# Ten shared-expert token tiles moved into the attention steps, six left over the dispatch, block fills issued by SyncE

## The chip, the cores and the metric

The kernel runs on one core of one Trainium2 chip. The metric is device time in microseconds; lower is better. Engines are named as in the profile: PE is TensorE (PEld its weight loads), DVE is VectorE, ACT is ScalarE, POOL is GpSimd, SP is SyncE.

## The reference

The input is x, 16 sequences of 128 tokens with 256 features, and a context of the same 16 x 128 tokens with 64 features. Two residual layers follow each other.

```python
x = x + attention(layernorm(x), ctx, ctx)       # 32 query heads, 8 key/value heads, head size 8
x = x + moe(layernorm(x))                       # on 2048 tokens of 256 features

scores = softmax(x2d @ wg_router.T)             # 32 experts
topk_w, topk_idx = top_k(scores, 6)             # weights made to sum to 1
xe = tokens placed in (expert, position) slots  # at most 768 slots for an expert, by order of arrival
ye = (silu(xe @ w_gate) * (xe @ w_up)) @ w_down # per expert, inner size 176
sh = (silu(x2d @ ws_gate) * (x2d @ ws_up)) @ ws_down   # shared expert, inner size 352
return sum over the 6 slots of topk_w * ye + sh
```

All arithmetic is in fp32; the attention's products are built from bf16 pieces of the fp32 operands.

## The kernel before, in words

**Attention steps.** One step handles one sequence of 128 tokens, a *token tile*. The steps run from -3 to 17 and are software pipelined: in step b TensorE does the key scores of tile b+1 (for the row maxima), the exponentiated scores and value products of tile b, the layer norm's transposes and router logits of tile b-1, and the positions of tile b-2 in the experts' regions. Within a step TensorE loops over the 8 key/value heads (`kv`). Steps 2 to 13 are the body of a loop over pairs of steps, the others are written out. A step begins on TensorE with the transposes of the row maxima (L765) and the value products of the second half of the heads of the tile before (`pv`, L849); two of the eight PSUM banks (`OB`, `OB + 1`) take the two halves. At `kv` 5 it transposes the normalised rows (L811), at `kv` 6 it multiplies them by the router (L823). The transposed rows, `n2T`, are also written to HBM by SyncE (L308).

**Scatter.** GpSimd, in step b, writes the 128 rows of tile b-2 with their weights six times, once per chosen expert, into `slot_rows` in HBM with indirect DMAs (L404), each 128 rows. The row buffer `rb` has two halves; ScalarE (L563) may write the half again when the six DMAs have landed (`pair_st`). GpSimd's order in a step is: statistics of the second norm, splitting the keys, values, statistics of the first norm, scatter.

**Shared stage.** The shared expert is treated as two more experts of inner size 176, so that its 16 token tiles make 32 half tiles. For each, TensorE transposes h (L698), does gate and up with the tokens stationary and 352 weight columns moving (L669), and the down product (L711, L713). ScalarE does Silu (L520), VectorE the product (L890). SyncE reads `n2T` back from HBM (L268) and writes the result to `acc1` (L326). Between these half tiles lie the matmuls and the VectorE chain that build the list of expert tiles (`tile_list`, L679 to L686 and L895 to L952).

**Fills.** An expert's last block of 128 rows must have no stale rows after its tokens. When the counts are known (L898), GpSimd writes 128 idle rows behind each of the 32 experts' tokens by indirect DMA (L484). SyncE then waits for the tables, scatters and fills (L342 to L347) and loads the first four expert tiles (L336), each from an address that it reads from a table in SBUF.

**Expert stage.** 128 expert tiles run the same three products with the expert's weights, preceded by a transpose of the rows (L651, L871), and GpSimd adds each result into `out` or `acc1` in HBM (L475). Four DMAs add `acc1` to `out` at the end (L506).

The order on every engine is the order in which its program is written; nothing is reordered by a planner. SyncE's queue in a step is: store x2, load x for the residual, three loads of expert weights, load x, load context, store `n2T`.

Of the kernel before, what the change touches and what calls it, by code (L numbers as in the profile page):

```python
# [32 lines left out]
P = 128  # L33
# [14 lines left out]
NSHARED = 2  # L48
NE2 = NEXP + NSHARED
SH_TILES = NSHARED * B  # L50
# [16 lines left out]
def build(nc, x, ctx, wrT, wgu, wdn0, wdn1, out):  # L67
# [5 lines left out]
    with es:  # L73
# [6 lines left out]

        wgu_s = sb("wgu_s", [P, NE2, 2, GU])
        wdn0_s = sb("wdn0_s", [P, NE2, D])
        wdn1_s = sb("wdn1_s", [P, NE2, D])
# [35 lines left out]
        sg = prx[:, 2 * D:2 * D + 2 * FF].rearrange("p (u d) -> p u d", u=2)  # L119
        st1 = sb("st1", [P, 6])  # L120
# [12 lines left out]
        n2T = hh[:, 1, :].rearrange("p (c t) -> p c t", c=2)  # L133
        x2 = sb("x2", [P, D])
# [21 lines left out]
        gone = qsf[:, 2 * MOE_TILES:3 * MOE_TILES].bitcast(U32)  # L156
        ixa = sb("ixa", [P, 8], U32)
# [11 lines left out]
        cum, ntl, cc, le, lec, one, onc, csl, flu = [OT[:, i * NEXP:(i + 1) * NEXP] for i in range(9)]  # L169
        fill = flu.bitcast(U32)  # L170
        nvb = OT[:, 9 * NEXP:9 * NEXP + P]
# [3 lines left out]
        SM, SE, CQ, OB, DB = 0, 2, 4, 5, 7  # L175

        XB, LB, GB, HB, YB = 0, 1, 2, 4, 6
# [9 lines left out]
        ixa_ready wj_ready x_tr xT_ready gu sg_ready h_ready h_tr hT_ready dn y_ready  # L187
# [6 lines left out]
        xs_in = [sem(f"xs_in{i}") for i in range(2)]  # L194
# [4 lines left out]
        fill_st = [sem(f"fill_st{i}") for i in range(4)]  # L199
# [30 lines left out]
        AHEAD = 4  # L230

        def tiles(eng, tile, first=0):


            for shared, count in ((True, SH_TILES), (False, MOE_TILES)):
                for r in range(first if shared else 0, 8):
                    tile(r, 0, r, shared)
                with eng.Fori(1, count // 8 - 1) as m:
                    for r in range(8):
                        tile(8 * m + r, m, r, shared)  # L240
                for r in range(8):
                    tile(count - 8 + r, count // 8 - 1, r, shared)

        def later(i, m, r, shared, k):

            if isinstance(i, int):
                if shared and i + k >= SH_TILES:
                    i, shared = i + k - SH_TILES, False
                else:
                    i = i + k  # L250
                return (i, i // 8, i % 8, shared) if i < MOE_TILES else None
# [899 lines left out]
```

## Time and profile before

| | us |
|---|---|
| median of 3 runs | 724.75 |
| lowest and highest | 721.3, 732.48 |
| profiled execution | 726.07 |
| its span, first to last instruction | 724.2 |
| mean granted TensorE clock of the span | 0.928 |

The span is the time between the first and the last instruction of the profiled execution; its own time is 1.9 us longer. Busy shares count an engine's instructions and not its waits. An fp32 matmul is recorded as two instructions; an fp32 transpose as one. A matmul's recorded duration includes its way through the array, so that consecutive ones overlap: the distance of their starts is what each costs.

### The profile page before, as it was taken

To read this page: it belongs to the slowest core of one execution; us is meant where nothing else is said; L and a number is where in the kernel's file an instruction comes from. 1 tells how busy PE (TensorE), PEld (TensorE's weight loads), DVE (VectorE), ACT (ScalarE), POOL (GpSimd) and SP (SyncE) were. 2 spreads that over 40 slices of the span, in tenths; PEclk is the share of its full clock that TensorE was granted. 3 is DMA by queue.
4 is the path that set the end of the run, shared out by engine and by line. 5 is a ranking of instruction groups with operands and counts; after the bars stand their busy time and mean duration, and the time that the engine had idled before them with its cause. 6 is when DMAs were issued, how large, how long until landed. Compare 5 with 4: busy or idle time off the path is not lost.

```text
span 724.2 us, 15658 instructions
## 1 busy us (share of the span) xinstructions
PE 640.2 (88%) x3559; PEld 402.0 (56%) x3560; DVE 310.8 (43%) x1118; ACT 350.8 (48%) x802; POOL 401.0 (55%) x521
## 2 busy tenths in 40 slices
PE   3888878787886878899999999999999999999990
PEld 2443434343333425566677666776676776666760
DVE  4578756585856642211133333333333333333320
ACT  4687867585766643233343444334434443344430
POOL 6227675755657465772045556655555556555652
PEclk9998978697979787999999999999999999999995
DMA  4236654544545463453245655565555555564206
GB/s 132 76 101 202 206 182 145 190 140 168 189 164 197 150 208 110 168 185 111 77 92 103 100 97 100 99 101 92 103 99 95 95 96 102 94 101 87 58 18 116
DMA packets 67115, 89.65 MB, mean 124 GB/s; under 512 B 15120, under 2 KB 56208, under 8 KB 66832
## 3 DMA queue, kind: packets, MB, share of 16 engines
q0 software_dynamic: 24896, 35.70, 25.4%
q1 hardware_dynamic: 42192, 53.63, 24.0%
q8 instruction: 12, 0.20, 0.1%
q14 instruction: 15, 0.12, 0.1%
HBM read 49.25 MB, written 46.30 MB: 132 GB/s over the span
## 4 chain that ended last, share of the span: by engine, by line
PE 68%; POOL 9%; issue 7%; DVE 5%; DMA 5%; ACT 3%; POOLq 0%; DVEq 0%; ACTq 0%
PE ps L669 29%; PE ps L711 9%; PE ps L713 9%; PE ps L698 6%; POOL slot_rows L404 5%; DMA slot_rows<-rowbuf,slot 5%; PE ps L651 4%; PE ps L849 3%; PE ps L643 2%; POOL rs L413 1%; DVE nm L977 1%; PE ps L754 1%; PE ps L747 1%; PE ps L789 1%; PE ps L823 1%
## 5 line engine op out<-in xcount | busy, mean ns | idle before, releaser
L669 PE MATMUL ps<-wgu_s,pr_or_xT_sg 128*128 (+1 forms) x640 | 231.3, 485 | 0.0
L890 DVE TENSOR_TENSOR at_n2T_or_h<-pr_or_xT_sg,ps 128x176 f32<-128x176 f32 x160 | 54.2, 339 | 265.0 <-ACT pr_or_xT_sg L520 265.0
L475 POOL DMA_INDIRECT out<-qT_or_xg_yy,ixa x64 | 99.6, 1556 | 106.7 <-issue 67.8
L669 PEld LDWEIGHTS ps<-wgu_s,pr_or_xT_sg 128*128 128x128 f32 x640 | 110.3, 192 | 51.3 <-issue 4.5
L475 POOL DMA_INDIRECT acc<-qT_or_xg_yy,ixa x64 | 99.8, 1559 | 69.5 <-ACT qT_or_xg_yy L614 46.1
L404 POOL DMA_INDIRECT slot_rows<-rowbuf,slot x96 | 95.6, 996 | 37.9 <-issue 25.4
L614 ACT ACTIVATE qT_or_xg_yy<-ps,wj 128x256 f32<-128x256 f32 x128 | 60.6, 474 | 113.0 <-PE ps L713 102.2
L977 DVE TENSOR_REDUCE nm<-ps 128x4 f32<-128x512 f32 x128 | 87.6, 687 | 54.8 <-PE ps L747 54.3
L520 ACT ACTIVATE pr_or_xT_sg<-ps 128x176 f32<-128x176 f32 x160 | 50.7, 317 | 119.9 <-PE ps L669 119.9
L711 PE MATMUL ps<-wdn_s,n_rem_or_hT 128*128 (+1 forms) x320 | 95.9, 381 | 0.6 <-ACT n_rem_or_hT L622 0.6
L713 PE MATMUL ps<-wdn_s,n_rem_or_hT 128*128 (+1 forms) x320 | 95.2, 379 | 0.0
L539 ACT ACTIVATE pr_or_xT_sg<-ps 128x512 f32<-128x512 f32 x128 | 75.3, 594 | 35.5 <-PE ps L789 34.7
L622 ACT ACTIVATE n_rem_or_hT<-ps 128x256 f32<-128x256 f32 x160 | 60.4, 378 | 20.6 <-PE ps L698 20.2
L698 PE MATMUL ps<-idf,at_n2T_or_h 128*128 128x128 f32 x320 | 64.8, 284 | 1.0 <-DVE at_n2T_or_h L1000 0.9
L713 PEld LDWEIGHTS ps<-wdn_s,n_rem_or_hT 128*128 128x128 f32 x320 | 60.9, 190 | 8.2
L747 PE MATMUL ps<-kT,qT_or_xg_yy 64*128 64x128 bf16 x512 | 52.0, 243 | 13.6 <-DVE nm L977 12.4
L698 PEld LDWEIGHTS ps<-idf,at_n2T_or_h 128*128 128x128 f32 x320 | 40.4, 141 | 30.8 <-DVE at_n2T_or_h L890 18.1
L784 PE MATMUL ps<-qT_or_xg_yy,kT 64*128 64x512 bf16 x128 | 52.2, 428 | 5.6 <-ACT pr_or_xT_sg L539 5.3
L711 PEld LDWEIGHTS ps<-wdn_s,n_rem_or_hT 128*128 128x128 f32 x320 | 51.2, 192 | 7.8 <-issue 1.6
L651 PEld LDWEIGHTS ps<-idf,qT_or_xg_yy 128*128 128x128 f32 x256 | 36.1, 141 | 33.3 <-issue 19.8
L747 PEld LDWEIGHTS ps<-kT,qT_or_xg_yy 64*128 64x128 bf16 x512 | 30.5, 104 | 42.1 <-issue 22.2
L871 DVE COPY pr_or_xT_sg<-ps 128x256 f32<-128x256 f32 x128 | 53.5, 418 | 0.0
(138 smaller groups left out, 753.0 us busy)
## 6 DMA issues: line engine op xcount, KB each, us to landing
qT_or_xg_yy<-slot_rows SPq DMA_DIRECT2D x128, 146.0 KB, 2.4
wgu_s<-wgu SPq DMA_DIRECT2D x17, 704.0 KB, 4.3
wdn_s<-wdn SPq DMA_DIRECT2D x34, 256.0 KB, 4.6
xq<-x SPq DMA_DIRECT2D x16, 128.0 KB, 4.1
xr<-x SPq DMA_DIRECT2D x16, 128.0 KB, 2.2
out<-x SPq DMA_DIRECT2D x16, 128.0 KB, 1.7
n_transposed<-at_n2T_or_h SPq DMA_DIRECT2D x16, 128.0 KB
pr_or_xT_sg<-n_transposed SPq DMA_DIRECT2D x16, 128.0 KB, 2.2
```

Of the source, the lines that this page charges most:

```text
L404: g.indirect_dma_start(xe_d.rearrange("b p c -> (b p) c"), bass.IndirectOffsetOnAxis(ap=slot[:, u, k:k + 1], axis=0), rb[:, u, :], None).t ...
L475: g.indirect_dma_start(acc_d[r % 2], bass.IndirectOffsetOnAxis(ap=ixa[:, r:r + 1], axis=0), yy[:, r % 4, :], None, bounds_check=T - 1, oob ...
L539: a.activation(pr[:, kv, :], ps[:, SE + kv % 2, :], ACT.Exp, scale=SCALE).then_inc(sig["expd"], 1)
L614: a.activation(yy[:, r % 4, :], ps[:, YB + r % 2, 0:D], ACT.Copy, scale=wj[:, r % 4:r % 4 + 1]).then_inc(sig["y_ready"], 1)
L622: a.activation(hT[:, w, :], ps[:, HB + w, 0:D], ACT.Copy).then_inc(sig["hT_ready"], 1)
L651: last = t.transpose(ps[:, XB, c * P:(c + 1) * P], xg[:, r % 4, c * P:(c + 1) * P], idf[:, :])
L669: last = t.matmul(ps[:, GB + w, 0:GU], x[:, c * P:(c + 1) * P], wgu_s[:, bass.ds(e, 1), c, :].rearrange("p a f -> p (a f)"), start=(c == 0 ...
L698: last = t.transpose(ps[:, HB + w, c * P:(c + 1) * P], hh[:, w, c * P:(c + 1) * P], idf[:, :])
L711: t.matmul(ps[:, bank, 0:D], hT[:, w, 0:P], wdn0_s[:, bass.ds(e, 1), :].rearrange("p a f -> p (a f)"), start=first, stop=False)
L713: t.matmul(ps[:, bank, 0:D], hT[:, w, P:2 * P], wdn1_s[:, bass.ds(e, 1), :].rearrange("p a f -> p (a f)"), start=False, stop=last_one).the ...
L747: last = t.matmul(ps[:, SM + kv % 2, g * S:(g + 1) * S], qT[rows, o, kv // 2, g * S:(g + 1) * S], kT[rows, o, kv // 2, :], start=True, sto ...
L977: v.tensor_reduce(nm[:, :, kv], ps[:, SM + kv % 2, :].rearrange("p (g t) -> p g t", g=G), X, ALU.max, negate=True).then_inc(sig["rowmax"], 1)
```

## The change

Ten token tiles of the shared expert are computed inside steps 2 to 11, tile b-2 in step b, from `n2T` as it lies in SBUF. The shared weights are stationary now and the 128 tokens move: the inner 352 rows are done in three chunks (128, 128 and 96), each with gate and up and two halves of the contraction, so twelve matmuls, and the result is h already transposed; three down matmuls follow. Chunks 0 and 1 are issued after heads 0 and 1, chunk 2 after head 4, the down product after head 7. Silu is written as x/2 times (1 + tanh(x/2)): Tanh on ScalarE, two VectorE operations, and the half is applied in the copy of the result. For this one PSUM bank is freed: both halves of the value products use one bank (`OB`), and the other (`SB`) holds the shared expert's chunks and result.

The other six token tiles run after the attention steps, with four banks in turn, around the matmuls that build the tables. SyncE loads their six `n2T` blocks, ahead of them. The 32 fills move from GpSimd's queue to SyncE's: VectorE copies the row numbers to a table, SyncE reads one after another and issues a plain DMA for each, with a store of a shared result after every eight. The down product of the last shared tile is issued after the first expert tile's transposes. The expert stage itself is unchanged, but for its first tile, which is now written out ahead of the loop.

```diff
+FS = 2 * FF
+SCH = 3
+SROWS = [P, P, FS - 2 * P]
+EARLY = 10
...
+        xs = prx[:, 5 * D:11 * D].rearrange("p (u c t) -> p u c t", u=B - EARLY, c=2)
...
+        hs0 = sb("hs_or_y", [P, SCH, P])
+        ysh = hs0[:, 0:2, :].rearrange("p j t -> p (j t)")
+        hss = [hs0, prx[:, 11 * D:11 * D + SCH * P].rearrange("p (j t) -> p j t", j=SCH)]
...
-        SM, SE, CQ, OB, DB = 0, 2, 4, 5, 7
-        XB, LB, GB, HB, YB = 0, 1, 2, 4, 6
+        SM, SE, CQ, OB, SB, DB = 0, 2, 4, 5, 6, 7
+        TA, TB, TY, LB = 0, 2, 4, 6
+        XB, GB, HB, YB = 0, 2, 4, 6
...
+        def early(b):
+            return not isinstance(b, int) or 2 <= b < EARLY + 2
...
+                if early(b):
+                    sp.wait_ge(sig["ysh_ready"], b - 1)
+                    sp.dma_start(acc_d[1][bass.ds((b - 2) * P, P), :], ysh[:, :]).then_inc(sig["ysh_st"], 16)
...
+                    for s in range(EARLY, B - 1):
+                        load_xs(s)
...
+            def store(s):
+                q = (s - EARLY) % 4
+                sp.wait_ge(sig["ysh_ready"], s + 1)
+                sp.dma_start(acc_d[1][s * P:(s + 1) * P, :], yy[:, q, :]).then_inc(ys_st[q], 16)
+            def fill(e):
+                row_at = nc.values_load(ftab[0:1, e:e + 1], engines=(mybir.EngineType.SP,), min_val=0,
+                                        max_val=NEXP * REGION - P, skip_runtime_bounds_check_because="a region's start and a count of tokens")
+                sp.dma_start(xe_d.rearrange("b p c -> (b p) c")[bass.ds(row_at, P), 0:XCOLS],
+                             rb[:, 1, 0:XCOLS]).then_inc(fill_st, 16)
...
+            sp.wait_ge(sig["fill_ready"], 1)
+            sp.wait_ge(sig["id_ready"], B)
+            for k in range(4):
+                for e in range(8 * k, 8 * k + 8):
+                    fill(e)
+                store(EARLY + k)
+            store(EARLY + 4)
...
-            for e in range(NEXP):
-                if e >= 4:
-                    pool.wait_ge(fill_st[e % 4], 16 * (e // 4))
-                g.indirect_dma_start(xe_d.rearrange("b p c -> (b p) c"),
-                                     bass.IndirectOffsetOnAxis(ap=fill[:, e:e + 1], axis=0),
-                                     rb[:, 1, :], None).then_inc(fill_st[e % 4], 16)
...
+            def tanh_a(s, bank, hs):
+                act.wait_ge(sig["sh_a"], s + 1)
+                a.activation(hs[:, 0:2, :], ps[:, bank, 0:2 * P].rearrange("p (j t) -> p j t", j=2), ACT.Tanh,
+                             scale=0.5).then_inc(sig["th_a"], 1)
...
+                        if early(b):
+                            act.wait_ge(sig["sh_b"], b - 1)
...
+                    if kv == 2 and early(b):
+                        if due(16 * (b - 2)):
+                            act.wait_ge(sig["ysh_st"], 16 * (b - 2))
+                        tanh_a(b - 2, SB, hs0)
+                    if kv == 5 and early(b):
+                        tanh_b(b - 2, SB, hs0)
+                if early(b):
+                    act.wait_ge(sig["sh_dn"], b - 1)
+                    a.activation(ysh[:, :], ps[:, SB, 0:D], ACT.Copy, scale=0.5).then_inc(sig["ysh_ready"], 1)
+                if isinstance(b, int) and b == B:
+                    late_tanh(EARLY)
+                if isinstance(b, int) and b == B + 1:
+                    late_tanh(EARLY + 1)
+                    late_y(EARLY)
...
+            def count_all():
+                pe.wait_ge(sig["run_ready"], B)
+                pe.wait_ge(sig["ysh_ready"], EARLY)
+                t.matmul(ps[:, LB, 0:NEXP], ones[:, :], run[:, 0, :], start=True, stop=True).then_inc(sig["cnt"], 1)
...
+            def shared_chunk(j, out_g, out_u, x):
+                for part, o_ in ((0, out_g), (1, out_u)):
+                    for c in range(2):
+                        last = t.matmul(o_, wsgu_s[:, c, part, j * P:j * P + SROWS[j]], x[:, c, :],
+                                        start=(c == 0), stop=(c == 1))
+                return last
+            def shared_down(s, bank, hs):
+                pe.wait_ge(sig["hs_a"], s + 1)
+                pe.wait_ge(sig["hs_b"], s + 1)
+                for j in range(SCH):
+                    last = t.matmul(ps[:, bank, 0:D], hs[0:SROWS[j], j, :], wsd_s[0:SROWS[j], j, :],
+                                    start=(j == 0), stop=(j == SCH - 1))
+                last.then_inc(sig["sh_dn"], 1)
...
+                x = xs[:, s - EARLY, :, :]
+                for j in range(2):
+                    last = shared_chunk(j, ps[:, TA + w, j * P:(j + 1) * P], ps[:, TA + w, (2 + j) * P:(3 + j) * P], x)
+                last.then_inc(sig["sh_a"], 1)
+                shared_chunk(2, ps[0:SROWS[2], TB + w, 0:P], ps[0:SROWS[2], TB + w, P:2 * P], x).then_inc(sig["sh_b"], 1)
...
+                    if kv == 0 and early(b):
+                        if due(b - 2):
+                            pe.wait_ge(sig["ysh_ready"], b - 2)
+                    if kv < 2 and early(b):
+                        last = shared_chunk(kv, ps[:, SB, kv * P:(kv + 1) * P], ps[:, SB, (2 + kv) * P:(3 + kv) * P],
+                                            n2T)
+                        if kv == 1:
+                            last.then_inc(sig["sh_a"], 1)
...
+                    if kv == 4 and early(b):
+                        pe.wait_ge(sig["hs_a"], b - 1)
+                        shared_chunk(2, ps[0:SROWS[2], SB, 0:P], ps[0:SROWS[2], SB, P:2 * P],
+                                     n2T).then_inc(sig["sh_b"], 1)
+                    if kv == 7 and early(b):
+                        shared_down(b - 2, SB, hs0)
+                if isinstance(b, int) and b == 1:
+                    pe.wait_ge(sig["ws_in"], 32)
+                if isinstance(b, int) and b == B:
+                    late_gu(EARLY)
+                if isinstance(b, int) and b == B + 1:
+                    count_all()
+                    late_gu(EARLY + 1)
+                    late_down(EARLY)
...
-                if due(2 * b + half - 1):
-                    pe.wait_ge(sig["o_free"], 2 * b + half - 1)
+                if due(2 * b + half):
+                    pe.wait_ge(sig["o_free"], 2 * b + half)
...
+            for s in range(EARLY + 2, B):
+                late_gu(s)
+                if s == EARLY + 2:
+                    turn_tables()
+                late_down(s - 1)
+            pe.wait_ge(sig["et_ready"], 3)
+            pe.wait_ge(sig["w_in"], 16 * 3 * (NEXP // 2))
+            pe.wait_ge(sig["hs_a"], B)
+            x_transpose(0, 0, 0)
+            late_down(B - 1)
+            pe.wait_ge(sig["hs_b"], B)
+            expert[0] = expert_of(0)
+            gate_up(0, 0, 0, expert[0])
+            x_transpose(1, 0, 1)
+            pe.wait_ge(sig["h_pad"], 1)
+            pe.wait_ge(sig["ysh_ready"], B)
+            tiles(pe, tile)
...
+            def shared_h(s, bank, hs):
+                dve.wait_ge(sig["th_a"], s + 1)
+                pa = ps[:, bank, :].rearrange("p (q j t) -> p q j t", q=2, j=2)
+                v.scalar_tensor_tensor(hs[:, 0:2, :], hs[:, 0:2, :], 1.0, pa[:, 0, :, :], ALU.add, ALU.mult).then_inc(sig["ga_a"], 1)
+                dve.wait_ge(sig["ga_a"], s + 1)
+                v.tensor_tensor(hs[:, 0:2, :], hs[:, 0:2, :], pa[:, 1, :, :], ALU.mult).then_inc(sig["hs_a"], 1)
...
                 rowmax(3)
+                if early(b):
+                    shared_h(b - 2, SB, hs0)
...
                 rowmax(6)
+                if early(b):
+                    shared_h2(b - 2, SB, hs0)
...
+                    for i in (2, 3, 4):
+                        tables(i)
+                    late_h(EARLY + 1)
```

## Rows read from the trace of the kernel before

**Rows 1.** The page: busy time of the engines; granted clock in 40 slices
```profile
PE 640.2 (88%) x3559; PEld 402.0 (56%) x3560; DVE 310.8 (43%) x1118; ACT 350.8 (48%) x802; POOL 401.0 (55%) x521
...
PEclk9998978697979787999999999999999999999995
```

**Rows 2.** Busy time by stage: stretch, length, engines, clock, DMA share, GB/s
```profile
48.50:207.40 158.90, 131.00 (x1062) 65.44 (x1062) 105.95 (x343) 113.26 (x210) 100.24 (x208) 0.84 0.51 173
...
275.00:363.00 88.00, 84.58 (x340) 56.10 (x339) 18.89 (x74) 29.84 (x83) 40.98 (x44) 0.94 0.40 133
...
363.00:704.00 341.00, 340.28 (x1527) 238.05 (x1526) 121.60 (x508) 137.23 (x383) 196.24 (x126) 1.00 0.53 92
```

**Rows 3.** Timeline of TensorE (start us, us): first transposes of a step
```profile
35.01 0.40 PE L765 MATMUL ps<-idb,mm 128*128 128x128 bf16 x4
...
48.52 0.40 PE L765 MATMUL ps<-idb,mm 128*128 128x128 bf16 x4
...
207.35 0.61 PE L765 MATMUL ps<-idb,mm 128*128 128x128 bf16 x4
```

**Rows 4.** Chain of waits, 109 to 143 us (start us, us)
```profile
129.75 5.22 DMA slot_rows<-rowbuf,slot
...
134.99 0.04 ACT rowbuf L563
```

**Rows 5.** Timeline of TensorE, same stretch (last column: idle before, releaser)
```profile
119.29 0.44 PE L811 MATMUL ps<-idf,rowbuf 128*128 128x128 f32 x2
...
120.36 0.62 PE L643 MATMUL ps<-idb,qs 128*128 128x128 bf16 x8 [0.63 <-DVE qs L1086]
...
135.65 0.69 PE L811 MATMUL ps<-idf,rowbuf 128*128 128x128 f32 x2 [2.26 <-ACT rowbuf L563]
```

**Rows 6.** Timeline of TensorE, matmuls at full clock
```profile
121.44 0.63 PE L823 MATMUL ps<-wr_s,at_n2T_or_h 128*128 128x32 f32 x4
...
121.91 0.63 PE L754 MATMUL ps<-idf,OT 128*128 128x128 f32 x4
...
300.00 1.35 PE L669 MATMUL ps<-wgu_s,pr_or_xT_sg 128*128 128x352 f32 x4
...
301.18 0.59 PE L711 MATMUL ps<-wdn_s,n_rem_or_hT 128*128 128x256 f32 x2
...
301.61 0.60 PE L713 MATMUL ps<-wdn_s,n_rem_or_hT 128*128 128x256 f32 x2
```

**Rows 7.** Timelines of VectorE and ScalarE, single operations
```profile
114.96 0.42 DVE L1041 TENSOR_TENSOR x<-at_n2T_or_h,xr 128x256 f32<-128x256 f32 x1
...
120.62 0.38 ACT L580 ACTIVATE at_n2T_or_h<-ps 128x256 f32<-128x256 f32 x1
...
275.68 1.28 ACT L520 ACT_TABLE_LOAD   x1
```

**Rows 8.** Timelines from the last logits to the first expert tile
```profile
273.96 1.06 PE L823 MATMUL ps<-wr_s,at_n2T_or_h 128*128 128x32 f32 x4 [0.47 <-ACT at_n2T_or_h L580]
...
287.49 0.25 DVE L898 TENSOR_SCALAR OT<-ps,jcol 128x32 uint32<-128x32 f32 x1
...
363.15 0.38 PE L698 MATMUL ps<-idf,at_n2T_or_h 128*128 128x128 f32 x2
```

**Rows 9.** Timelines of GpSimd and SyncE: fills; loads with addresses from a table
```profile
293.63 0.96 POOL L484 DMA_INDIRECT slot_rows<-rowbuf,OT  x1 [0.30 <-issue]
...
294.89 0.96 POOL L484 DMA_INDIRECT slot_rows<-rowbuf,OT  x1 [0.30 <-issue]
...
345.30 2.80 SPq L336 DMA_DIRECT2D qT_or_xg_yy<-slot_rows  x4
...
348.64 0.42 SPq L326 DMA_DIRECT2D acc<-qT_or_xg_yy  x1
```

**Rows 10.** DMA issues: line, queue, KB each, median us to landing
```profile
qT_or_xg_yy<-slot_rows SPq DMA_DIRECT2D x128, 146.0 KB, 2.4
```

More of the change, by code:

```diff
@@ L228, in has, with tiles, later @@
             return not isinstance(b, int) or 0 <= b + off < B
[L230 to L240, printed above, removed]
+        def early(b):
+            return not isinstance(b, int) or 2 <= b < EARLY + 2
+        def tiles(eng, tile):
+            for r in range(8):
+                tile(r, 0, r)
+            with eng.Fori(1, MOE_TILES // 8 - 1) as m:
                 for r in range(8):
-                    tile(count - 8 + r, count // 8 - 1, r, shared)
-        def later(i, m, r, shared, k):
+                    tile(8 * m + r, m, r)
+            for r in range(8):
+                tile(MOE_TILES - 8 + r, MOE_TILES // 8 - 1, r)
+        def later(i, m, r, k):
             if isinstance(i, int):
[L247 to L251, printed above, removed]
-            return (i + k, m + (r + k) // 8, (r + k) % 8, shared)
-        def nth(i, shared):
-            return i + 1 if shared else i + 1 + SH_TILES
+                i = i + k
+                return (i, i // 8, i % 8) if i < MOE_TILES else None
+            return (i + k, m + (r + k) // 8, (r + k) % 8)
         @block.sync
@@ L349, in _ @@
                 load_rows(i, i)
-            for i in range(4):
-                sequence(B - 4 + i, i)
+            store(B - 1)
             for i in range(4, 8):
@@ L696, in h_transpose @@
[L696 removed]
+                pe.wait_ge(sig["h_ready"], i + 1)
                 for c in range(2):
@@ L716, in _, with down @@
-            expert = {}
-            def tile(i, m, r, shared):
-                if shared:
-                    if isinstance(i, int):
-                        tile_list(i)
-                    expert[0] = NEXP + r % 2
-                nx, nx2 = later(i, m, r, shared, 1), later(i, m, r, shared, 2)
+            def down(i, m, r, e):
+                w = r % 2
+                pe.wait_ge(sig["hT_ready"], i + 1)
+                t.matmul(ps[:, YB + w, 0:D], hT[:, w, 0:P],
+                         wdn0_s[:, bass.ds(e, 1), :].rearrange("p a f -> p (a f)"), start=True, stop=False)
+                t.matmul(ps[:, YB + w, 0:D], hT[:, w, P:2 * P],
+                         wdn1_s[:, bass.ds(e, 1), :].rearrange("p a f -> p (a f)"), start=False, stop=True).then_inc(sig["dn"], 1)
@@ L724, in tile @@
+            expert = {}
+            def tile(i, m, r):
+                nx, nx2 = later(i, m, r, 1), later(i, m, r, 2)
                 if nx:
-                    expert[1] = NEXP + (r + 1) % 2 if nx[3] else expert_of(nx[0])
-                if not shared and r == 0 and (not isinstance(i, int) or i > 0):
+                    expert[1] = expert_of(nx[0])
+                if r == 0:
                     expert[0] = expert_of(i)
-                h_transpose(i, m, r, shared)
+                h_transpose(i, m, r)
@@ L729, in tile @@
                 if nx:
                     gate_up(*nx, expert[1])
-                if nx2 and not nx2[3]:
-                    x_transpose(*nx2[:3])
-                down(i, m, r, shared, expert[0])
+                if nx2:
+                    x_transpose(*nx2)
+                down(i, m, r, expert[0])
                 expert[0] = expert[1]
@@ L853, in _ @@
             steps(pe, step)
-            tiles(pe, tile, 1)
+            for s in range(EARLY + 2, B):
+                late_gu(s)
[14 more added lines that the diff above has]
+            tiles(pe, tile)
         @block.vector
```

256 lines of the change are left out of this document (127 added, 129 removed).

## The prediction

> **What bounds the kernel now.** I read the page first: TensorE is busy 88% of the span and its granted clock is low (0.6 to 0.8) in slices among the first sixteen alone [rows 1]. The view by stage splits the span [rows 2]: the ten attention steps that will receive work (48.5 to 207.4 us) run with TensorE busy 131 of 158.9 us at a mean clock of 0.84; from the last router logits to the first expert tile (275 to 363) it is busy 84.6 of 88.0; the expert tiles are 340.3 of 341.0 busy at full clock. So the expert stage is bound by TensorE and not touched, and the change must be priced in the other two.
>
> Within attention, the first transposes of each step mark its start [rows 3]. Step 1, which has no scatter yet, takes 48.52 - 35.01 = 13.5 us. The ten steps 2 to 11 take 207.35 - 48.52 = 158.8, so 15.9 each. The chain of waits says why [rows 4]: the last of the six scatters of a token tile lands at 134.97, after 5.22 us on the queues, and only then may ScalarE write the row buffer again. TensorE meets this as a wait of 2.26 us before the transposes at L811, and there the matmuls run cold (1.2 of 2.4 GHz), 0.69 instead of 0.44 for the same pair a step earlier; other waits are short, as the 0.63 at L643 [rows 5]. So these steps have slack on TensorE, but only some 2.4 us above the 13.5 of a step without it.
>
> **The change, part by part.** *Removed:* the shared stage, 32 half tiles. It fills most of the 88 us of [rows 2] with TensorE work and is also what covers the dispatch tables and the fills.
>
> *Added in ten steps: TensorE.* A token tile is 12 matmuls that stream 128 columns and three that stream 256; each fp32 matmul is two records. The 352-column records follow each other at (301.18 - 300.00)/4 = 0.295 us, 0.84 ns a column, so 128 columns stream in 0.107. No row has this shape as a plain matmul. Below, the L823 records (32 columns, a new 128-wide weight load each) come every (121.91 - 121.44)/4 = 0.117; above, load and stream one after the other would be 0.117 + 0.107 = 0.224 [rows 6]. I take 0.117, because in the L669 rows the load is wholly hidden behind the stream. 24 x 0.117 = 2.8; the down part is six records of 256 columns, which come every (301.61 - 301.18)/2 = 0.215: 1.3. A tile is 4.1 us (upper end 6.7).
>
> The Trainium skill, "TensorE: Matmul & The Clock Gate", section "Back-to-back issue gap", speaks against the stationary-weight form: it says that for a stream of load and matmul pairs both set the spacing, 81 ns against 56 isolated at 128 bf16 columns. By that ratio, an estimate from the page, a record would be 0.155, a tile 5.0 and the whole sum some 9 us more.
>
> *Added in ten steps: the others.* ScalarE gets two Tanh and one copy, about 0.38 + 0.3 + 0.38 by L580; VectorE two operations of 256 columns at 0.42 (L1041) and two shorter, some 1.4, plus handovers [rows 7]. The new order on TensorE has waits: its third chunk overwrites the first and waits for VectorE (hs_a), with the key scores of the next heads queued behind it and VectorE's row maxima behind those; the down part waits for hs_b and the next step stands behind it. The nearest path from the second chunk is an exponential in front, Tanh 0.38, two VectorE operations 0.84, handovers: about 2.3, against two head iterations and the value matmuls of TensorE in between, about the same. I take 0 to 1.7 us a step for this, 0.6. One OB bank instead of two puts each value matmul behind the quotient before it; that quotient is written before the end of the step, ahead of the value matmuls, which still wait for the exponentials then: nothing, and up to 0.5 a step if VectorE runs late. The output copy and its SyncE store replace a copy and a store of the old stage; SyncE's wait for ysh_ready holds the next step's loads, which are used a step later: nothing. Tanh beside Exp: if it needed its own table, four loads a step of 1.28 us (the switch to Silu, [rows 7]) would be 51 us; no row has Tanh, so this is the upper end, and zero the value taken.
>
> The Trainium skill, "ScalarE: Activation LUTs", section "Table sets: the hidden batching unit", lists Tanh in the set of Exp; by it the price is zero.
>
> So a step is 13.5 + 4.1 = 17.6, less about 1.0 of short waits that the chunks now fill, plus 0.6 for VectorE, plus 0.3 for the scatter chain: it is 2.3 us later than TensorE at L811 now, the longer steps give it some 4 more, and the chunks that go before the statistics take about 2 of them away, so that the stall is nearly gone. That makes 17.5. Ten steps are 175 instead of 158.8: **+16 us**, with bounds of -5 (all of it in stalls, and the clock stays at 2.4 GHz) and +41 (nothing absorbed).
>
> *The dispatch.* Counted from the last logits, which end at 275.02, the first expert tile's transposes now come at 363.15, after 88.1 us [rows 8]. After the change: the gate and up of tile 10 runs cold as the logits there do (1.06 for four records against 0.63 warm), 24 x 0.22 = 5.3; Tanh and VectorE's four operations, to 7; one-hot and counts 1.2; position and count matmuls to 8.8; slots and the table of fills, to 9.9 (now 287.49, 12.5 after). Then SyncE fills. A GpSimd fill came every 294.89 - 293.63 = 1.26 us; a SyncE load whose address is read from a table came every 0.82 (four in 2.80, three gaps and one issue of some 0.35 to 0.4) [rows 9]. 32 x 0.82 = 26.2 and four stores at 0.5 make it 38.1. A landing of 2.4, a load issue of 0.5 and another landing of 2.4 [rows 10] give 43.4. TensorE's cover, five gate and up, five down and the tables, 5 x 4.1 + 0.5 = 21, ends at 30, so it **idles 13 us**, then runs the last down (2.6), the first expert gate and up (2.5) cold, Silu, VectorE: transposes at 50, and a cold rest of 1. Saved: 88 - 51 = **37 us**. Ends: 0.35 an issue lets TensorE's own work decide (saved 50), 1.26 gives 23.
>
> The late tiles cost nothing more: the fills outlast them. The six scatters of the last tile run beside the fills. If the fills were shorter, TensorE's 21 us would be next. *Expert stage and end:* unchanged.
>
> **Sum.** 726.1 (the profiled execution, 1.9 above its span) + 16 - 37 = 705. That execution is 1.3 above the median of 724.75 (runs 721.3 to 732.48), so 704.
>
> **The rivals.** (a) *Filled stalls.* The ten steps stay bound by the scatter chain and the new matmuls lie in its waits, with the clock held up: +3 instead of +16, 692. For it: 27.9 us without TensorE in those steps and the clock of 0.84. Against: the steps without stall are already 13.5.
>
> (b) *All on the path.* TensorE takes its order as written, and the chunks come before key scores on which VectorE waits: +41, 730. Against: waits of 0.6 to 2.3 us in the rows.
>
> (c) *Weight loads in the open.* 0.224 a record: a tile costs 6.7, 2.6 more than the sum has, 731. Against: the 0.117 pitch. This is where the rule on issue gaps, worked out above, points.
>
> (d) *Slower: round trips.* The third chunk waits for ScalarE and VectorE, key scores and row maxima queue behind it, and the loop TensorE to VectorE to TensorE turns once more a step: 4.1 on the path plus one more trip of about 2.1 (0.38 + 0.84 and four handovers) is 6.2 a step, 62 in all: 751. It decides from 5.2 a step, where the 37 saved and 2% are gone. For it: VectorE is busy 106 of 158.9 us and waits in turn. Against: the chunks lie two heads apart.
>
> (e) *The fills do not speed up.* If the transfers, not the issue, set the 1.26, the saving is 23 and the time 719. Against: the loads at 0.82 move as many bytes.
>
> **How the numbers follow.** Forecast 0.50 (its own range 695 to 717), (a) 0.17, (b) 0.16, (c) 0.06, (d) 0.08, (e) 0.03. The range of 690 to 730 takes in the forecast, most of (a), (e) and half of (b). A measurement here tells about 2% from no change, 14.5 us, so below 710 is faster: 0.8 of the forecast and (a), 0.57; (b), (c), (e) and the rest of the forecast are 0.35; (d) 0.08 is slower.
>
> **What would show it.** Step starts 17.5 apart in steps 2 to 11 and the L811 wait under 1 us; chunk records 0.12 apart; no table load between Exp and Tanh; SyncE fills 0.82 apart; TensorE idle for some 13 us before the first expert tile, whose transposes come 50 us after the last logits. Steps above 19.6 or fills at 1.26 would prove me wrong, as would a dispatch that ends before TensorE's late tiles.

## The result, and the profile after

The changed kernel takes **678.33 us** (median of 4 runs, 673.6 to 682.44) against 723.68 for the kernel before beside it: a ratio of 0.938, with an interval of 0.928 to 0.949. Forecast were 704 us and a range from 690. The sign was right, the gain more than twice the size. The profiled execution took 673.6 us, with a span of 671.8.

The page's line of TensorE and its granted clock in 40 slices, kernel after:

```profile
PE 600.1 (89%) x3719; PEld 404.8 (60%) x3720; DVE 319.2 (48%) x1149; ACT 334.9 (50%) x770; POOL 370.1 (55%) x489
...
PEclk9989999999998887887999999999999999999995
```

The low clock of the attention steps [rows 1] is gone but for slice 3, which lies ahead of step 2; what is left of it lies behind the ten steps, in slices 13 to 19. Busy time by stage, kernel after (columns as in [rows 2]: the stretch, its length, each engine's busy time with its instructions, granted clock, DMA share, GB/s):

```profile
48.50:201.90 153.40, 148.04 (x1361) 95.24 (x1360) 115.98 (x380) 120.35 (x241) 97.62 (x206) 1.00 0.55 184
265.00:310.00 45.00, 30.20 (x191) 27.89 (x190) 15.31 (x62) 5.94 (x18) 8.84 (x10) 0.77 0.54 175
310.00:655.00 345.00, 340.73 (x1537) 241.54 (x1535) 122.53 (x509) 138.62 (x386) 198.80 (x128) 1.00 0.53 91
```

The first line is the surprise: the ten steps that took in ten shared token tiles are not 16 us longer than [rows 2], they are 5 us shorter, with TensorE busy for 148 of 153 us at full clock. The timeline of TensorE, first transposes of a step (answers [rows 3]):

```profile
48.35 0.40 PE L836 MATMUL ps<-idb,mm 128*128 128x128 bf16 x4
64.12 0.39 PE L836 MATMUL ps<-idb,mm 128*128 128x128 bf16 x4
...
201.86 0.39 PE L836 MATMUL ps<-idb,mm 128*128 128x128 bf16 x4
```

After two steps of 15.7 us the others are 15.26 us each, to the hundredth. What ScalarE waited for at the row buffer between 48 and 202 us (us in total, times, longest), first the kernel before, then after:

```profile
ACT rowbuf L563 <- DMA slot_rows<-rowbuf,slot: 13.7, 5, 3.4
```

```profile
ACT rowbuf L596 <- DMA slot_rows<-rowbuf,slot: 1.3, 1, 1.3
```

Four of the five waits are gone, and the fifth is 1.3 us. The dispatch, kernel after, in the timelines of TensorE and of SyncE (answers [rows 8] and [rows 9]):

```profile
263.37 1.06 PE L900 MATMUL ps<-wr_s,at_n2T_or_h 128*128 128x32 f32 x4 [0.47 <-ACT at_n2T_or_h L615]
...
307.69 0.66 PE L696 MATMUL ps<-idf,qT_or_xg_yy 128*128 128x128 f32 x2 [12.84 <-DMA qT_or_xg_yy<-slot_rows]
...
313.39 0.44 PE L777 MATMUL ps<-idf,at_n2T_or_h 128*128 128x128 f32 x2 [0.91 <-DVE at_n2T_or_h L1018]
```

```profile
274.19 6.98 SPq L335 DMA_DIRECT2D slot_rows<-rowbuf  x8
...
297.37 5.97 SPq L335 DMA_DIRECT2D slot_rows<-rowbuf  x8
...
305.39 2.80 SPq L346 DMA_DIRECT2D qT_or_xg_yy<-slot_rows  x4
```

From the end of the last logits (263.37 + 1.06 = 264.43) to the transposes of the first expert tile's h at 313.39 (L777) it is now 49.0 us, against 88.1 before. The span shrank by 724.2 - 671.8 = 52.4 us, all but 0.3 of it in these stretches:

| stretch | before | after | difference | forecast |
|---|---|---|---|---|
| steps 2 to 11 | 158.8 | 153.5 | -5.3 | +16 |
| end of step 11 to the last logits | 67.7 | 62.6 | -5.1 | 0 |
| last logits to the first expert transposes | 88.1 | 49.0 | -39.1 | -37 |
| from there to the end | 361.0 | 358.4 | -2.6 | 0 |

So the dispatch did what was forecast, and the question is the first line: how can ten steps take in ten tiles and become shorter?

### The profile page after: what moved, and what is told of

Read it like the earlier page. It is cut to its first block, busy times and chain, and to the rows that moved or that the text cites. A ratio compares the mean times of both kernels' runs of the same rounds, so it can differ in the third digit from the quotient of the medians.

```text
span 671.8 us, 15483 instructions
## 1 busy us (share of the span) xinstructions
PE 600.1 (89%) x3719; PEld 404.8 (60%) x3720; DVE 319.2 (48%) x1149; ACT 334.9 (50%) x770; POOL 370.1 (55%) x489
## 4 chain that ended last, share of the span: by engine, by line
PE 77%; DVE 4%; ACT 4%; issue 4%; SPq 4%; POOL 2%; DMA 2%; DVEq 0%; POOLq 0%; ACTq 0%
PE ps L709 26%; PE ps L786 8%; PE ps L788 8%; PE ps L937 5%; PE ps L732 5%; PE ps L777 4%; PE ps L696 4%; PE ps L858 3%; PE ps L818 3%; PE ps L741 2%; PE ps L688 2%; PE ps L853 2%; SPq L335 2%; PE ps L825 2%; SPq L333 2%
## 5 line engine op out<-in xcount | busy, mean ns | idle before, releaser
L709 PE MATMUL ps<-wgu_s,pr_or_xT_sg 128*128 x512 | 185.2, 484 | 0.2 <-DVE pr_or_xT_sg L977 0.2
L1018 DVE TENSOR_TENSOR at_n2T_or_h<-pr_or_xT_sg,ps 128x176 f32<-128x176 f32 x128 | 43.3, 338 | 206.5 <-ACT pr_or_xT_sg L553 206.5
L709 PEld LDWEIGHTS ps<-wgu_s,pr_or_xT_sg 128*128 128x128 f32 x512 | 87.1, 189 | 44.8 <-issue 2.9
L786 PE MATMUL ps<-wdn_s,n_rem_or_hT 128*128 x256 | 76.6, 381 | 0.6 <-ACT n_rem_or_hT L668 0.6
L788 PE MATMUL ps<-wdn_s,n_rem_or_hT 128*128 x256 | 76.1, 379 | 0.0
L696 PE MATMUL ps<-idf,qT_or_xg_yy 128*128 128x128 f32 x256 | 49.1, 274 | 12.8 <-DMA qT_or_xg_yy<-slot_rows 12.8
L977 DVE COPY pr_or_xT_sg<-ps 128x256 f32<-128x256 f32 x128 | 53.7, 419 | 14.0 <-PE ps L696 13.8
L788 PEld LDWEIGHTS ps<-wdn_s,n_rem_or_hT 128*128 128x128 f32 x256 | 48.6, 190 | 6.6
L777 PE MATMUL ps<-idf,at_n2T_or_h 128*128 128x128 f32 x256 | 49.0, 273 | 0.9 <-DVE at_n2T_or_h L1018 0.9
L668 ACT ACTIVATE n_rem_or_hT<-ps 128x256 f32<-128x256 f32 x128 | 48.3, 377 | 0.9 <-PE ps L777 0.9
L858 PE MATMUL ps<-mT,kvsel 64*128 64x512 bf16 x128 | 48.5, 399 | 0.0
L937 PE MATMUL ps<-pr_or_xT_sg,vx 128*32 128x512 f32 x256 | 38.2, 673 | 7.3 <-ACT pr_or_xT_sg L572 7.3
```

Source lines behind the costliest of these rows:

```text
L696: last = t.transpose(ps[:, XB, c * P:(c + 1) * P], xg[:, r % 4, c * P:(c + 1) * P], idf[:, :])
L709: last = t.matmul(ps[:, GB + w, 0:GU], x[:, c * P:(c + 1) * P], wgu_s[:, bass.ds(e, 1), c, :].rearrange("p a f -> p (a f)"), start=(c == 0 ...
L777: last = t.transpose(ps[:, HB + w, c * P:(c + 1) * P], hh[:, w, c * P:(c + 1) * P], idf[:, :])
L786: t.matmul(ps[:, YB + w, 0:D], hT[:, w, 0:P], wdn0_s[:, bass.ds(e, 1), :].rearrange("p a f -> p (a f)"), start=True, stop=False)
L788: t.matmul(ps[:, YB + w, 0:D], hT[:, w, P:2 * P], wdn1_s[:, bass.ds(e, 1), :].rearrange("p a f -> p (a f)"), start=False, stop=True).then_ ...
L858: t.matmul(ps[:, SE + kv % 2, :], kvsel[rows, kv, :], mT[rows, :], start=False, stop=True).then_inc(sig["s2"], 1)
```

## The experiments

The theories were first: **A**, two floors, TensorE's own sum at full clock against the loop of scatter, landing and row buffer; **B**, the half clock alone made the old steps long; **C**, something else in the edit (the single bank, the order) made them shorter. Then a fourth came out of the traces: **D**, the last scatter of a token tile collides with the step's weight loads.

**Without the ten tiles.** The changed kernel with its shared work in the steps taken out of TensorE, ScalarE and VectorE; the stores stay, and those rows of the result are not computed.

```diff
-                    if kv < 2 and early(b):
-                        last = shared_chunk(kv, ...)
...
-                    if kv == 7 and early(b):
-                        shared_down(b - 2, SB, hs0)
...
-                if early(b):
-                    shared_h(b - 2, SB, hs0)
```

> The changed kernel without the shared expert's work in steps 2 to 11: no chunks, no Tanh, no VectorE operations, no down product (the ten token tiles get zeros); the single value bank, the six late tiles and the SyncE fills stay. With that work a step took 15.26 us at a clock of 1.00. Theory A (two floors: a step takes the longer of TensorE's own work at full clock and the scatter loop over GpSimd, DMA and the row buffer, which is near 15 us): steps of 15.3 to 16 again, waits of 2 to 4 us at the row buffer, clock near 0.85, the whole within 8 us of the changed kernel although 45 us of TensorE work are gone. Theory B (the cold clock alone made the old steps long): the same here, 15.5 to 16. Theory C (the side edits, as the single bank and the moved stores, made the steps shorter): steps of 13.5 or less, the whole 17 us or more below the changed kernel.

Measured: 690.75 us, ratio 0.947 (0.939 to 0.955). With ten tiles of work less it is **not faster** than the changed kernel; by the medians it is 12 us slower, though the intervals of the two ratios overlap (the next run makes it firm). Steps 2 to 11 by stage:

```profile
48.20:213.60 165.40, 132.58 (x1061) 67.58 (x1060) 106.02 (x343) 113.42 (x210) 100.34 (x209) 0.83 0.52 174
```

They take 16.5 us each, more than the 15.9 of the old ones and more than any of the three theories had, at the same low clock. So nothing else in the edit shortened the steps (C falls): the added work itself did. First transposes of its steps, timeline of TensorE:

```profile
113.44 0.61 PE L827 MATMUL ps<-idb,mm 128*128 128x128 bf16 x4
...
128.36 0.40 PE L827 MATMUL ps<-idb,mm 128*128 128x128 bf16 x4
...
147.03 0.61 PE L827 MATMUL ps<-idb,mm 128*128 128x128 bf16 x4
```

Steps of 14.9 and 18.7 us take turns, and so do warm (0.40) and cold (0.61) transposes.

**The matmuls alone.** All fifteen matmuls of a tile stay in each step, the down product on a block of ones. Tanh, VectorE's four operations, the copy of the result and the waits for them are left out, but for one wait of ScalarE for the third chunk; the shared rows are not computed.

```diff
+                    if kv == 7 and early(b):
+                        for j in range(SCH):
+                            t.matmul(ps[:, SB, 0:D], ones[0:SROWS[j], :], wsd_s[0:SROWS[j], j, :], ...)
```

> As the run without the early work, but TensorE still issues all fifteen matmuls of a token tile in each of steps 2 to 11, at the same places and with the same shapes, without waits for ScalarE and VectorE, whose part is left out (the results are used by nothing). If TensorE's own sum sets the step (theories A and B): 15.2 to 15.3 us at clock 1.00, the same as the real work. If the waits and the added ScalarE and VectorE work cost anything: shorter than 15.0.

Measured: 673.73 us, ratio 0.924 (0.915 to 0.933), clear of the kernel without the tiles: adding the matmuls took 2.5% off. Steps 2 to 11:

```profile
49.10:202.20 153.10, 147.12 (x1361) 95.53 (x1361) 107.77 (x343) 114.76 (x212) 100.49 (x206) 1.00 0.55 186
```

They take 153.1 us, as in the changed kernel (153.4). ScalarE's and VectorE's added work and the waits for it cost nothing in them.

**Two chunks.** The same with the first two chunks of gate and up alone, 16 records a step.

```diff
-                    if kv == 4 and early(b):
-                        last = shared_chunk(2, ...)
...
-                    if kv == 7 and early(b):
-                        for j in range(SCH):
-                            t.matmul(ps[:, SB, 0:D], ...)
```

> As the run before, but with the first two chunks only: 16 records, about 2 us of matmuls in each of steps 2 to 11 and no down product. Theory A (scatter loop as a floor near 15): steps of 14.8 to 15.5, with short waits at the row buffer. Theory B (clock alone): the chunks keep the clock up, so a step is TensorE's own 10.8 plus 2, 12.8 to 13.6, and the whole is 15 us or more below the changed kernel.

Measured: 668.91 and 680.72 us, too far apart for a ratio; the trace is that of the first. Step 3 stalls (20.65 us) and step 4 takes 16.03; then the steps lock at 13.47 and 14.03 to 14.13 us in turn:

```profile
98.40:194.50 96.10, 87.30 (x855) 52.57 (x855) 74.14 (x239) 79.25 (x147) 71.22 (x148) 1.00 0.63 213
```

Seven steps in 96.1 us are 13.7 each, at full clock. A floor of about 15 us under the loop of scatter and row buffer, as A had it, does not exist.

**Four row buffers.** The kernel without the ten tiles, with four row buffers and slot lists instead of two; the loop over steps is unrolled by four for it.

```diff
-        rb = sb("rowbuf", [P, 2, XROW])
+        rb = sb("rowbuf", [P, 4, XROW])
```

> As the run without the early work, but with four row buffers instead of two (and four slot lists), so that the row buffer is free three steps after its scatter was begun and not in the next one; the step loop is unrolled by four for it, and some small tensors share space with others (the ten token tiles get ones). Theory A: the floor is now GpSimd's own work, about 13.7 us a step (1.4 + 2.0 + 1.4 for the norms and keys, 1.0 + 7.6 for the scatter), so 13.5 to 14.2 a step, no wait at the row buffer, and a clock of 0.95 or more. Theory B: the clock needs work in TensorE, and without the chunks it stays near 0.85: 15 or more.

Measured: 655.6 us, ratio 0.899 (0.892 to 0.907), 35 us less than with two buffers. Steps 2 to 11:

```profile
49.10:185.40 136.30, 117.74 (x1062) 58.88 (x1062) 105.52 (x341) 112.75 (x210) 97.46 (x205) 0.92 0.62 207
```

13.6 us each, and ScalarE waits for no landing. So an undisturbed step is 13.6 us, and the old 15.9 were that and a stall at the row buffer. The clock rises to 0.92 without any work added to TensorE; that is against B. What holds the step at 13.6 us was not tested. But why is the scatter late in one kernel and not in another, with the same six issues?

**What the traces show side by side.** GpSimd's last scatter of a tile, SyncE's weight loads of the step (704, 256 and 256 KB), and ScalarE's next write, kernel before; then the kernel after (timelines of the three engines; start us, us):

```profile
129.75 0.96 POOL L404 DMA_INDIRECT slot_rows<-rowbuf,slot  x1 [0.30 <-issue]
...
129.88 0.36 SPq L297 DMA_DIRECT2D wgu_s<-wgu  x1
...
134.99 0.60 ACT L563 ACTIVATE rowbuf<-x,nb,rs 128x256 f32<-128x256 f32 x1 [3.35 <-DMA slot_rows<-rowbuf,slot]
```

```profile
129.91 0.96 POOL L416 DMA_INDIRECT slot_rows<-rowbuf,slot  x1 [0.30 <-issue]
...
131.77 0.36 SPq L297 DMA_DIRECT2D wgu_s<-wgu  x1
...
133.86 0.60 ACT L596 ACTIVATE rowbuf<-x,nb,rs 128x256 f32<-128x256 f32 x1
```

Before, the loads are issued 0.13 us behind the last scatter's start, and the write that waits for the landing starts 4.3 us after the scatter's issue ends (130.71 to 134.99). After, the loads come 0.9 us behind the issue's end, and the write at 133.86, 3.0 us after that end, does not wait. In steps 2 to 11 of the kernel before, the one without tiles and the one with two chunks, each wait of 2.9 us or more has the loads issued 0.8 to 1.0 us ahead of the end of the scatters' issue. Where they lie between 0.3 us ahead and 0.8 behind, the write comes 2.4 to 2.8 us after that end and waits 1.2 at most; where they come later still, it does not wait for the landing. One row does not fit: in step 3 of the kernel after, the loads come 0.4 behind and the write still waits 1.3, while in three later runs (the changed kernel again, the fills split, the fills on GpSimd) the same 0.4 goes without a wait. So the place of the loads does not decide alone.

The geometry explains why a longer step is safe. A set of scatters starts some 13.1 us into its step and is issued over 7.4 us, so it ends 20.5 - T into the next one, T being the step's length; the loads are issued 6.2 to 6.8 us into a step that follows no stall. T of 15.26 puts the end at 5.2, well ahead; T of 13.6 puts it at 6.9, in the way, where a few tenths decide. The turns come with a second delay: a stalled step lets the next set end early (1.6 to 2.6 us in, in the kernel before and the one without tiles), so the step behind it, of 14.4 to 14.9 us, does not wait for a landing; but the set of this short step starts only 14.2 to 14.8 us in, just ahead of the step's end, and ends 7.5 us into the next one, whose loads come at 6.65. That one collides again. Why the set of a short step starts late was not tested.

**The kernel before, loads first.** D's test, on the whole kernel before: SyncE issues the step's weight loads at the head of its step, ahead of the wait for x2.

```diff
+                if has(b, 0):
+                    e = 2 * b
+                    sp.dma_start(wgu_s[:, bass.ds(e, 2), :, :], ...)
...
                 if has(b, -1):
                     if due(b):
                         sp.wait_ge(sig["x2_ready"], b)
...
-                if has(b, 0):
-                    e = 2 * b
-                    sp.dma_start(wgu_s[:, bass.ds(e, 2), :, :], ...)
```

> The kernel before, whole, with one edit: SyncE issues a step's three weight loads (1.2 MB) at the head of its step, ahead of the wait for x2, instead of behind it. Theory D (collision): in the kernel before, each wait of ScalarE for the row buffer of over 2.8 us follows a scatter set whose last scatter was issued within 0.2 us of the weight loads; that scatter lands 4.1 to 4.6 us after its set instead of 2.4, and the wait starves TensorE and halves its clock. With the loads ahead, the wait falls below 0.7 us, the steps become 13.4 to 14.3 us, steps 2 to 11 take 136 to 143 us instead of 159, and the kernel takes 698 to 710. Rival (two row buffers are too few whatever the loads do): waits of about 3 us in every second step stay, within 1% of the kernel before. Rival (the loads then collide with the first scatters of the set and with the loads of x): steps of 16 us or more, not faster, perhaps 730.

Measured: 702.56 us, ratio 0.970 (0.961 to 0.979). Steps 2 to 11 by stage, and ScalarE's waits at the row buffer between 48 and 202 us:

```profile
47.50:184.70 137.20, 111.45 (x1061) 57.37 (x1060) 105.23 (x341) 112.72 (x210) 97.52 (x205) 0.99 0.59 197
```

```profile
ACT rowbuf L563 <- DMA slot_rows<-rowbuf,slot: 6.2, 9, 1.2
```

13.7 us a step instead of 15.9, and the clock is at 0.99 with no shared work inside: moving three DMA issues gave the old kernel 21.6 us in these steps. The waits did not all fall below 0.7 as expected (up to 1.2), and TensorE's longest wait for the written rows is 0.9 us instead of 3.1. D holds for the long stalls, and so does the order of cause: with the stall the cold clock went too. By what way the loads delay the scatter (engines, queues or memory that they share) no run separates.

**Without the tiles, loads first.** The same move in the kernel without the ten tiles (their rows not computed).

> The changed kernel without the ten shared tiles inside its steps (their rows of the result are stored without being computed), and with the weight loads at the head of SyncE's step: the step that the change starts from, without the collision. Theory (the ten tiles cost what they add to an undisturbed step): steps 2 to 11 take 136 to 141 us, 13.6 to 14.1 each, so a tile inside a step costs 15.3 less 13.8, about 1.5 us, and the kernel takes 654 to 663, some 28 to 36 us less than the same kernel with the loads where they were (690.75). Rival (TensorE without the shared work falls to half clock by itself, collision or none): steps of 15 us or more, 675 or more.

Measured: 662.7 us, ratio 0.915 (0.904 to 0.925), 28 us under the same kernel with the loads behind x2. Steps 2 to 11:

```profile
48.90:189.80 140.90, 118.36 (x1062) 59.36 (x1061) 105.47 (x341) 112.71 (x210) 97.92 (x205) 0.93 0.61 200
```

14.1 us a step. The undisturbed base is thus 13.6 to 14.1 us in three kernels, and a tile inside a step adds 1.3 to 1.7 us to it. The clock is 0.93 here and 0.92 with four row buffers, so some cold stretches remain without a stall of 2.9 us; where they come from stays open.

**The dispatch: fills split, and fills back on GpSimd.** The changed kernel again, as the measure on this chip; with 12 of the 32 fills on GpSimd; with all 32 there.

> The changed kernel unaltered, as the measure for the others on this chip. All theories: 673 to 683, ten steps of 15.3 us, and about 12.8 us of TensorE without work before the first expert tile's rows.

```diff
-                for e in range(8 * k, 8 * k + 8):
+                for e in range(PFILL + k, NEXP, 4):
                     fill(e)
...
+            for e in range(PFILL):
+                ...
+                g.indirect_dma_start(xe_d..., bass.IndirectOffsetOnAxis(ap=frow[:, e:e + 1], axis=0),
+                                     rb[:, 1, :], None).then_inc(fill_pst[e % 4], 16)
```

> The changed kernel, with 12 of the 32 block fills given to GpSimd as indirect stores and 20 left on SyncE. Theory (the fills set the end of the dispatch): SyncE's 20 fills at 0.87 us take 17.4 us instead of some 29 with their last store, so the rows of the first expert tile come about 11 us earlier and TensorE's 12.8 us without work there shrink to 2 to 5 us: 8 to 11 us less than the changed kernel beside it, about 667 to 670. Rival (TensorE's six late tiles or the tables of VectorE set the end): under 2 us less. Rival (the fills are limited by the DMA engines, not by their issue): under 4 us less, with the fills' landings late on both queues.

> One part of the change undone: all 32 block fills on GpSimd, by indirect stores, behind its last scatter; the shared tiles stay inside the steps. Theory: 32 fills at 1.27 us take 40.5 us from the end of the last scatter, against some 29 on SyncE from 9 us earlier; the first expert tile's rows come 17 to 21 us later and TensorE idles 30 to 34 us: 695 to 702. So SyncE's fills are worth about 20 us of the change. Rival (the order of the queues matters little, since six late tiles fill the time): under 685.

Measured, in this order: the changed kernel again 679.71 us (ratio 0.937, 0.929 to 0.946), fills split 671.94 (0.924, 0.915 to 0.933), all on GpSimd 692.23 (0.956, 0.944 to 0.969). TensorE's wait for the first expert tile's rows (us in total, times, longest), with the fills split, then all on GpSimd:

```profile
PE ps L708 <- DMA qT_or_xg_yy<-slot_rows: 7.0, 1, 7.0
```

```profile
PE ps L707 <- DMA qT_or_xg_yy<-slot_rows: 30.4, 1, 30.4
```

The fills set the end of the dispatch. Split, they shorten TensorE's idle time from 13.8 us in the repeated run to 7.0, not to the 2 to 5 expected, since GpSimd's share can start only behind its last scatter and ends 2 us after SyncE's. All on GpSimd, the last logits to the transposes of the first expert tile's h take 67.1 us: of the 39.1 us that the dispatch gained, 21.0 come from the shared tiles that left it and 18.1 from SyncE's fills, which are issued closer together and also start 7 us sooner, as GpSimd's stand behind its last scatter. By the medians the difference to the changed kernel is 12.5 us, below the 15 to 22 expected: the unaltered kernel's profiled execution carries a stall of 3.6 us at the row buffer in step 13, where no tile lengthens the step, and the other carries one of 0.9.

**Both edits, and twelve tiles.** Loads first and 12 fills on GpSimd; then with twelve tiles inside the steps, four in the dispatch and ten fills on GpSimd.

> The changed kernel with both edits: 12 fills on GpSimd, and the weight loads at the head of SyncE's step. Theory (a step with a shared tile inside is TensorE's own sum at full clock, and its 15.26 us already keep the scatters clear of the loads): the ten steps stay at 15.2 to 15.3 us, and the whole is that of the split fills alone, less 0 to 2 us for the first steps: 665 to 670. Rival (the loads still delay the steps of the changed kernel): steps of 14.5 us or less and 660 or less. Rival (the loads ahead delay the loads of x and the transposes): steps of 15.6 us or more, 672 or more.

> The changed kernel with twelve shared tiles inside the steps and four in the dispatch, ten fills on GpSimd and the weight loads at the head of SyncE's step. Theory: two more steps at 15.3 us instead of 13.5 to 14 without a stall cost 3 us; the dispatch is bound by the fills and loses only the time of a store or two on SyncE, 1 to 3 us, so the time stays within 4 us of the kernel with ten tiles and both edits (670): 665 to 672, TensorE's time without work in the dispatch up from 6 to 12 to 15 us. Rival (TensorE's late tiles bound the dispatch): 5 to 7 us less, 663 to 665.

Measured: 670.15 us, ratio 0.924 (0.915 to 0.933), and 671.25 (0.923, 0.913 to 0.933). In both, steps 2 to 11 stay at 15.26 to 15.8 us, although ScalarE now waits 0.2 to 1.2 us at the row buffer in most of them: at that length a step is TensorE's own sum, and a wait of this size elsewhere is slack. A longer one is not. In step 12 ScalarE waits 2.4 us in both kernels, with the loads 3.9 us ahead of the end of the scatters' issue; with twelve tiles this step holds a tile too, and it takes 19.55 us (step starts and ScalarE's write, twelve tiles):

```profile
201.04 0.39 PE L848 MATMUL ps<-idb,mm 128*128 128x128 bf16 x4
...
220.59 0.63 PE L848 MATMUL ps<-idb,mm 128*128 128x128 bf16 x4
```

```profile
211.87 0.60 ACT L608 ACTIVATE rowbuf<-x,nb,rs 128x256 f32<-128x256 f32 x1 [2.41 <-DMA slot_rows<-rowbuf,slot]
```

So loads first is worth something only in the short step, and it does not keep every scatter clear. With twelve tiles TensorE's idle time in the dispatch is 14.3 us, step 12 loses some 4 us, and nothing is won. The best kernel here is 1.4% under the changed one by the two ratios, whose intervals touch; that is less than can be told from no change with these runs.

## Why the prediction was wrong

**The failed step** is the sum for a step, 17.5 us and so +16 over ten. Measured 15.35 a step (153.5 over ten, so -5.3). Its terms, against the kernel before with loads first, the old work without the stall:

- *Base 13.5*: 13.7. Right, and it was right to count on 13.5 and not on the old 15.9. But the reading of it was wrong: the prediction took it as almost full of TensorE's work, "less about 1.0 of short waits". TensorE is busy 111.45 of 137.2 us there, so 2.6 us a step are free. After the change it is 148.04 of 153.4, 0.5 free. **The term of 1.0 measured 2.0**, the largest part of the miss. The run with two chunks shows it directly: with TensorE busy for 12.5 us a step (87.30 over seven) instead of 11.1, a step still takes 13.7.
- *Tile 4.1*: the busy time grew by (148.04 - 111.45)/10 = 3.7 us a step. The price of the records was good, as these rows of TensorE's timeline after show:

```profile
128.54 1.06 PE L732 MATMUL ps<-at_n2T_or_h,wsgu_s 128*128 128x128 f32 x8
130.06 1.16 PE L732 MATMUL ps<-at_n2T_or_h,wsgu_s 128*128 128x128 f32 x8
...
139.43 1.56 PE L741 MATMUL ps<-wsd_s,hs_or_y 128*128 128x256 f32 x6
```

 Eight records of some 0.28 in 1.06 and 1.16 us follow each other every 0.11 and 0.13 us: the 0.117 taken from [rows 6] held, and with it rival (c) falls. The estimate of 0.155 drawn from the Trainium skill, "TensorE: Matmul & The Clock Gate", section "Back-to-back issue gap", is not what this trace shows for these fp32 records: at 0.11 to 0.13 us each they stay near the 0.107 of the stream, so the weight load was mostly hidden behind it.
- *VectorE and handovers 0.6, scatter chain 0.3*: nothing; the matmuls alone gave the same step within 0.4 us over ten steps, and nine of the ten have no wait for a landing. Rival (d), the extra round trip, falls with them, and (b), all on the path, with the steps. No table load occurs in these ten steps, so Tanh beside Exp cost zero, as taken; this agrees with the Trainium skill, "ScalarE: Activation LUTs", section "Table sets: the hidden batching unit".

Together: 1.0 + 0.4 + 0.6 + 0.3 less 0.2 for the base are 2.1 us a step, 21 us in all.

That the stall would nearly vanish was right, but in part by luck: the prediction let the longer step outlast a late landing, and did not know that the same length also moves the scatters ahead of the loads, so that no late landing is left to outlast.

**Rival (a)** named the mechanism, matmuls in waits with the clock held up, and had 0.17. Its size was off too: it kept +3 us, since it left the scatter chain as the bound. As measured, the longer step moved the scatters clear of the loads and the chain ceased to bind. The lower bound of -5 for these steps was reached (-5.3), and the range did not take it in.

What the rows had offered: [rows 4] shows a landing 5.22 us after the scatter's issue, where [rows 10] has 2.4 for a plain load of nearly the same size. The view of DMA issues of the kernel before gives the median of all 96 scatters (last number, us from issue to landing):

```profile
slot_rows<-rowbuf,slot POOLq DMA_INDIRECT x96, 2.5
```

The prediction used the 5.22 to say that there is a stall and never asked why this landing took twice the usual time; the loads issued 0.13 us after the scatter were in the trace.

**The dispatch** held nearly line by line: fills from 9.8 us after the last logits (9.9 said), issued every 0.80 to 0.95 us (0.82 said), TensorE idle for 12.84 us (13 said), transposes of h at 49.0 (50 said), saved 39.1 (37 said). Rival (e) falls: SyncE's fills are faster than the 1.26 of GpSimd, and the run with all fills on GpSimd shows by how much.

**Unforeseen**: the tail of attention, -5.1 us in the profiled execution, but 66.2 us long and so only -1.5 in the repeated one; it moves with the stalls of these steps, which carry no tile. The expert stage, -2.6, the same within 0.3 us in the repeated run and with all fills on GpSimd; its cause was not tested and stays open.

## What to carry to other kernels

Before pricing work that is added to a loop, count the free time of the engine in a loop turn that runs undisturbed, not in the average turn, and find out why a wait on the critical chain is as long as it is: here the landings at twice the usual time had 1.2 MB of loads issued beside them. A change that lengthens a turn shifts every queue against every other, so a stall that hangs on two issues 1 us apart can go away, or come, by accident. And try the cheap cure alone: moving three DMA issues gave the old kernel 3%.

## What the runs showed of the hardware that was not expected

- Less work was slower: without the ten tiles' matmuls the kernel took 690.75 us, with them 673.73, because without them its steps fell into the turn of a short one (14.9 us) and a long one (18.7 us), at a granted clock of 0.83 over the ten steps against 1.00.
- The landing of a 160 KB scatter of 128 rows went with which of two queues was first by a microsecond: at most 2.4 to 2.8 us after its issue's end with the 1.2 MB of loads from 0.3 us ahead of that end to 0.8 behind (3.9 once, in step 3 of the kernel after), 4.0 to 4.6 us with the loads 0.8 to 1.0 us ahead, 6.1 once (read from the next write, which waited). With the loads 3.4 to 4.2 us ahead, in the kernel with both edits, the next write came 3.2 to 4.3 us after the issue's end in steps 3 to 11, and 5.2 us after it in step 12.
- TensorE's clock was in the main a consequence: 0.84 over the ten steps before [rows 2], 0.99 in the same work once the loads were moved.
